# Attention by four heads and 256 queries, with value sums and denominators in four column tiles

**Profiler page.** One profiled execution on the slowest core, in us unless ns is written; L12 is line 12 of the kernel. 1 busy time (PEld: TensorE's weight loads), 2 busy tenths in 40 slices (PEclk: granted clock), 3 DMA queues, 4 the chain that ended last, 5 costly groups with the idle time before them and its releaser, 6 DMA issues.

```text
span 577.2 us, 12563 instructions; the slowest of 8 cores (571.9 to 577.2 us)
## 1 busy us (share of the span) xinstructions
PE 533.3 (92%) x4545; PEld 246.6 (43%) x4545; DVE 259.8 (45%) x409; ACT 344.7 (60%) x482; POOL 178.6 (31%) x207
## 2 busy tenths in 40 slices
PE   1789899899899999999999999999999999999986
PEld 1344444444344444444444443444444444444443
DVE  5420356655455444333333255635444354443562
ACT  2452556665666665667767666767666575665151
POOL 1210355232121201110112143653535535343351
PEclk9989999999999999999999999999999999999999
DMA  8899900111122110100005464222122221111103
GB/s 180 193 170 163 150 1 2 39 37 37 38 56 56 37 38 1 37 2 2 1 2 79 70 139 81 74 74 68 43 74 76 73 76 74 41 72 40 70 2 145
DMA packets 18077, 37.73 MB, mean 65 GB/s; under 512 B 3401, under 2 KB 9569, under 8 KB 18017
## 3 DMA queue, kind: packets, MB, share of 16 engines
q1 hardware_dynamic: 7601, 26.31, 14.3%
q0 software_dynamic: 10416, 10.62, 13.3%
HBM read 39.15 MB, written 8.39 MB: 82 GB/s over the span
## 4 chain that ended last, share of the span: by engine, by line
PE 77%; ACT 6%; issue 6%; DVE 6%; DMA 4%; DVEq 0%; ACTq 0%; POOL 0%; SPq 0%; POOLq 0%
PE fb L594 36%; PE sc L672 12%; PE pv_o L690 9%; PE pv_d L694 8%; PE sc L597 6%; ACT p_sb L838 4%; PE fb L597 3%; DMA wv<-wqkv 2%; DMA k_fm<-x 1%; DVE stats L719 1%; DVE stats L720 1%; DMA x_in<-x 1%; PE fb L655 1%; ACT xn_b L816 1%; PE fb L643 1%
## 5 line engine op out<-in xcount | busy, mean ns | idle before, releaser
L838 ACT ACTIVATE p_sb<-sc 128x1024 bf16<-128x1024 f32 (+1 forms) x320 | 268.1, 891 | 119.9 <-PE sc L672 119.7
L565 POOL TENSOR_TENSOR p_sb<-p_sb,tri_sb 128x256 bf16<-128x256 bf16 x128 | 87.6, 696 | 281.2 <-ACT p_sb L838 280.2
L690 PE MATMUL pv_o<-p_sb,v_sb 128*64 128x512 bf16 (+3 forms) x640 | 111.4, 349 | 2.5 <-POOL p_sb L565 1.6
L694 PE MATMUL pv_d<-p_sb,ones 128*64 128x512 bf16 (+3 forms) x640 | 109.2, 347 | 0.0
L672 PE MATMUL sc<-qa,k_fm 64*128 64x512 bf16 (+3 forms) x640 | 91.6, 349 | 14.5 <-ACT p_sb L838 11.6
L594 PE MATMUL fb<-wv,xnt 128*64 128x512 bf16 x608 | 76.1, 383 | 1.3 <-DVE wq L793 0.9
L583 POOL TENSOR_TENSOR wq<-wq,bfn_bc 128x512 f32<-128x512 f32 x32 | 40.9, 1300 | 75.1 <-DVE xn_b L736 57.2
L594 PE MATMUL fb<-xnt,wk 128*64 128x512 bf16 x496 | 61.8, 383 | 0.9 <-DVE qa L771 0.9
L594 PE MATMUL fb<-xnt,wq 128*64 128x512 bf16 x496 | 60.9, 382 | 0.0
L672 PEld LDWEIGHTS sc<-qa,k_fm 64*128 64x128 bf16 x640 | 24.9, 93 | 77.0 <-issue 71.0
L690 PEld LDWEIGHTS pv_o<-p_sb,v_sb 128*64 128x64 bf16 x640 | 36.9, 110 | 33.8 <-issue 5.4
(11 more groups left out here) (83 smaller groups left out, 449.5 us busy)
## 6 DMA issues: line engine op xcount, KB each, us to landing
x_in<-x SPq DMA_DIRECT2D x22, 512.0 KB, 3.5
y<-wq SPq DMA_DIRECT2D x16, 512.0 KB, 2.6
xnt<-x SPq DMA_DIRECT2D x6, 512.0 KB, 3.7
k_fm<-x SPq DMA_DIRECT2D x4, 512.0 KB, 8.5
wq<-wqkv POOLq DMA_DIRECT2D x2, 1024.0 KB, 24.3
wk<-wqkv POOLq DMA_DIRECT2D x2, 1024.0 KB, 30.0
wq<-wffn POOLq DMA_DIRECT2D x1, 2048.0 KB, 17.6
wk<-wproj POOLq DMA_DIRECT2D x1, 2048.0 KB, 19.6
```

What stands on the lines that cost most here:

```text
L565: e.tensor_tensor(part, part, tri01[:].unsqueeze(1).broadcast_to((128, 2, 128)), ALU.mult).then_inc(s_mask, 1)
L690: e.matmul(pv_o[64 * hd:64 * hd + 64, off:512], v_sb[:, ki, (2 * p + hd) * 64:(2 * p + hd + 1) * 64], p_sb[:, n % P_BUFS, hd, off:512], st ...
L694: i = e.matmul(pv_d[64 * hd:64 * hd + 64, off:512], ones[:], p_sb[:, n % P_BUFS, hd, off:512], start=(ki == 0), stop=(ki == 4 * g + 3), ti ...
L838: e.activation(p_sb[:, n % P_BUFS, :, off:512], sc[:, n % 2, :, off:512], AF.Exp, bias=0.0, scale=0.125).then_inc(s_exp, 1)
```

**Starting point.**

| | before |
|---|---|
| time, median of 3 runs | 578.4 us (578.05 to 579.16) |
| profiled execution: its time, span of its slowest core | 578.71 us, 577.2 us |
| TensorE (PE) busy, matmuls | 533.3 us (92%), 4,545 |
| ScalarE (ACT) busy | 344.7 us (60%) |
| VectorE (DVE) busy | 259.8 us (45%) |
| GpSimd (POOL) busy | 178.6 us (31%) |
| PE busy from 250 to 350 us, from 350 to 450 us | 98.85 us, 98.23 us |
| PE busy from 520 to 577 us | 48.43 us |
| pv_o and pv_d matmuls of all shapes | 640 and 640 |
| pv_o and pv_d matmuls of 512 columns | 448 and 448 |

**Task.**

```python
x = x + attn(layernorm(x))      # 16 heads of 64, causal, with bqkv, Wproj, bproj
x = x + ffn(layernorm(x))       # x @ W.T + b + (x @ V_r) @ C.T, rank 32

q, k, v = split(x @ Wqkv + bqkv)
a = softmax(where(causal, q @ k.T / 8, -inf))
out = (a @ v) @ Wproj + bproj
```

**Modification.** Attention goes by four heads and 256 queries: a batch is two key blocks for two head pairs and half as many queries. The scores of a key block are four matmuls of 256 columns in two row tiles. A head has 32 rows of the result of its own: its 64 value columns are summed in two passes of 32 (d = 0, 1), side by side in one bank, and its denominator once, on the same 32 rows; each pass is four matmuls in four column tiles. The dense chains beside attention are cut in four column tiles as well. The copies of the sums and the reciprocals have two buffers. The value bias and the projection weight are loaded with their rows in the new order, the weight by eight transfers. The steps are dealt out anew: Q and K of the first two pairs in the head, the projection and feed-forward of a 256-row group as soon as it is complete, two tiles instead of four in the part behind attention, and the Ln and Exp of a normalisation apart from its statistics.

```diff
-    n = T - 4
+    n = T - 2
...
-    batches = [(g, p, b) for g in range(G) for p in range(NP) for b in range(2 * g + 2)]
+    B = T // 2
+    batches = [(g, q, b) for g in range(B) for q in range(NQ) for b in range(g + 1)]
...
+    opens = {w.end_of["P", t, 0] - 2 + half: place[t // 2, NQ - 1, t // 2] + 3 for t in range(T - 2) for half in range(2)}
...
-        while at < mid and (w.items[at][0] <= 2 * credit or j == len(batches) - 1):
+        while at < mid and opens.get(at, 0) <= j and (w.items[at][0] <= 2 * credit or j == len(batches) - 1):
...
                     if n_head <= n < n_mid:
-                        for c in (0, 64):
-                            i = e.matmul(bank(n)[c:c + 64, :], lhsT(kc)[:, c:c + 64], rhs(kc), start=(kc == 0),
+                        for c in range(0, 128, 32):
+                            i = e.matmul(bank(n)[c:c + 32, :], lhsT(kc)[:, c:c + 32], rhs(kc), start=(kc == 0),
                                          stop=(kc == KC - 1), tile_position=(0, c), skip_group_check=True)
...
-                    for hd in range(2):
-                        i = e.matmul(sc[:, n % 2, hd, off:512], k_fm[64 * hd:64 * hd + 64, p, ki * 128:(ki + 1) * 128],
-                                     qa[64 * hd:64 * hd + 64, p, g * 512 + off:(g + 1) * 512], start=True, stop=True,
-                                     tile_position=(64 * hd, 0), skip_group_check=True)
+                    for pp in range(2):
+                        for hd in range(2):
+                            i = e.matmul(sc[:, n % 2, hd, 256 * pp + off:256 * pp + 256],
+                                         k_fm[64 * hd:64 * hd + 64, 2 * q + pp, ki * 128:(ki + 1) * 128],
+                                         qa[64 * hd:64 * hd + 64, 2 * q + pp, g * 256 + off:(g + 1) * 256], start=True, stop=True,
+                                         tile_position=(64 * hd, 0), skip_group_check=True)
...
-                    for hd in range(2):
-                        e.matmul(pv_o[64 * hd:64 * hd + 64, off:512], v_sb[:, ki, (2 * p + hd) * 64:(2 * p + hd + 1) * 64],
-                                 p_sb[:, n % P_BUFS, hd, off:512], start=(ki == 0), stop=(ki == 4 * g + 3),
-                                 tile_position=(0, 64 * hd), skip_group_check=True)
-                    for hd in range(2):
-                        i = e.matmul(pv_d[64 * hd:64 * hd + 64, off:512], ones[:],
-                                     p_sb[:, n % P_BUFS, hd, off:512], start=(ki == 0), stop=(ki == 4 * g + 3),
-                                     tile_position=(0, 64 * hd), skip_group_check=True)
+                    for d in range(2):
+                        for h in range(4):
+                            e.matmul(pv_o[32 * h:32 * h + 32, d, off:256], v_sb[:, ki, 256 * q + 64 * h + 32 * d:256 * q + 64 * h + 32 * d + 32],
+                                     p_sb[:, n % P_BUFS, 2 * (h % 2) + h // 2, off:256], start=(ki == 0 and d == 0),
+                                     stop=(ki == 2 * g + 1), tile_position=(0, 32 * h), skip_group_check=True)
+                    if ki == 0 and m > 0:
+                        pe.wait_ge(s_ld, m)
+                    for h in range(4):
+                        i = e.matmul(pv_d[32 * h:32 * h + 32, off:256], ones[:],
+                                     p_sb[:, n % P_BUFS, 2 * (h % 2) + h // 2, off:256], start=(ki == 0), stop=(ki == 2 * g + 1),
+                                     tile_position=(0, 32 * h), skip_group_check=True)
```

More of the change, by code:

```diff
@@ L17 @@
 NP = H // 2
+NQ = H // 4
 DMA16 = 16
@@ L76, in ln_a, with ln_s, ln_r @@
         w.side("ST", t)
+        w.side("RS", t)
+    def ln_s(t):
+        w.side("ST", t)
+    def ln_r(t):
         w.side("RS", t)
@@ L121, in beside @@
     w.side("TB")
-    w.unit("Q", 0, 0)
-    w.unit("K", 0, 0)
+    for p in range(2):
+        w.unit("Q", 0, p)
+        w.unit("K", 0, p)
     head = len(w.items)
@@ L126, in beside @@
     w.side("LD", 9)
-    for p in range(1, NP):
+    for p in range(2, NP):
         w.unit("Q", 0, p)
@@ L143, in beside @@
             if nxt < T and k % each == 0:
-                ln_a(nxt + k // each)
+                ln_s(nxt + k // each)
             if nxt < T and k % each == 1:
+                ln_r(nxt + k // each)
+            if nxt < T and k % each == 2:
                 ln_b(nxt + k // each)
@@ L157, in beside @@
             if chain == ("K", G - 1, NP - 1):
-                w.side("LWP")
+                w.side("LWP", 0)
                 for t in range(T + 3, T + 5):
@@ L163, in beside @@
             w.unit("WE", dc, oh)
+            if 0 < 2 * dc + oh < KC:
+                w.side("LWP", 2 * dc + oh)
     def stats(i):
@@ L171, in stats @@
             w.side("XB", i + 3, 1)
-        ln_a(T + i)
+        ln_s(T + i)
     def norm(i):
@@ L191, in beside @@
     w.unit("P", 1, 0)
+    ln_r(T)
     norm(0)
@@ L195, in beside @@
     w.unit("HT", 0)
+    ln_r(T + 1)
     for i in range(2, n):
@@ L201, in beside @@
         ffn(i - 2, 0)
+        ln_r(T + i)
         w.unit("HT", i - 1)
         ffn(i - 2, 1)
+    norm(n - 1)
+    mid = len(w.items)
     ffn(n - 2, 0)
-    norm(n - 1)
+    w.unit("HT", n - 1)
     ffn(n - 2, 1)
[L207 to L210, removed]
     w.unit("P", n, 0)
@@ L213, in beside @@
     stats(n)
+    ln_r(T + n)
     w.unit("P", n + 1, 0)
+    norm(n)
     w.unit("P", n + 1, 1)
-    norm(n)
     stats(n + 1)
-    w.unit("P", n + 2, 0)
+    ln_r(T + n + 1)
+    ffn(n - 1, 0)
     w.unit("HT", n)
-    w.unit("P", n + 2, 1)
     norm(n + 1)
-    stats(n + 2)
-    w.unit("P", n + 3, 0)
+    ffn(n - 1, 1)
+    ffn(n, 0)
     w.unit("HT", n + 1)
[L225 to L229, removed]
     ffn(n, 1)
-    norm(n + 3)
     ffn(n + 1, 0)
-    w.unit("HT", n + 3)
     ffn(n + 1, 1)
-    for i in (n + 2, n + 3):
-        ffn(i, 0)
-        ffn(i, 1)
     return w, head, mid
@@ L244, in schedule @@
     units = w.numbered()
-    batches = [(g, p, b) for g in range(G) for p in range(NP) for b in range(2 * g + 2)]
+    B = T // 2
+    batches = [(g, q, b) for g in range(B) for q in range(NQ) for b in range(g + 1)]
     place = {x: j for j, x in enumerate(batches)}
-    weight = [sum(0.1 + 0.23 * (4 - max(0, ki - 4 * g)) + (0.3 if ki >= 4 * g else 0.0) for ki in (2 * b, 2 * b + 1))
-              for g, p, b in batches]
-    weight = [x + (0.5 if b == 1 else 0.0) for x, (g, p, b) in zip(weight, batches)]
+    weight = [sum(0.1 + 0.46 * (2 - max(0, ki - 2 * g)) + (0.3 if ki >= 2 * g else 0.0) for ki in (2 * b, 2 * b + 1))
+              for g, q, b in batches]
+    weight = [x + (0.3 if j > 1 and batches[j - 2][2] == batches[j - 2][0] else 0.0) for j, x in enumerate(weight)]
     done = [0.0]
@@ L256, in schedule @@
     due = [(len(batches), mid)]
-    for g in range(G):
+    for tb in range(G):
         for p in range(NP):
[L259 to L263, removed]
+            if tb > 0 or p > 1:
+                due.append((max(place[2 * tb, p // 2, 0] - 2, 0), w.end_of["Q", tb, p]))
+                due.append((max(place[2 * tb, p // 2, 2 * tb] - 2, 0), w.end_of["K", tb, p]))
+        if tb > 1:
+            due.append((place[2 * tb, 0, 2 * tb] - 1, w.end_of["V", tb, 3, 1]))
+    opens = {w.end_of["P", t, 0] - 2 + half: place[t // 2, NQ - 1, t // 2] + 3 for t in range(T - 2) for half in range(2)}
     steps = [step for _, step in w.items[:head]]
@@ L270, in schedule @@
     for j, batch in enumerate(batches):
-        g, p, b = batch
+        g, q, b = batch
         first[batch] = n
         for ki in (2 * b, 2 * b + 1):
-            steps.append(("S", n, g, p, ki))
+            steps.append(("S", n, g, q, ki))
             n += 1
@@ L285, in schedule @@
         if j > 0:
-            g0, p0, b0 = batches[j - 1]
+            g0, q0, b0 = batches[j - 1]
             for ki in (2 * b0, 2 * b0 + 1):
-                steps.append(("PV", first[batches[j - 1]] + ki % 2, g0, p0, ki))
-            if b0 == 2 * g0 + 1:
-                steps.append(("NE", NP * g0 + p0, g0, p0))
+                steps.append(("PV", first[batches[j - 1]] + ki % 2, g0, q0, ki))
+            if b0 == g0:
+                steps.append(("NE", NQ * g0 + q0, g0, q0))
         if j > 1:
[L292 to L295, removed]
+            g0, q0, b0 = batches[j - 2]
+            if b0 == g0:
+                steps.append(("NM", NQ * g0 + q0, g0, q0))
+    assert at == mid
+    g, q, b = batches[-1]
     for ki in (2 * b, 2 * b + 1):
-        steps.append(("PV", first[batches[-1]] + ki % 2, g, p, ki))
-    steps.append(("NE", NP * g + p, g, p))
-    steps.append(("NM", NP * g + p, g, p))
+        steps.append(("PV", first[batches[-1]] + ki % 2, g, q, ki))
+    steps.append(("NE", NQ * g + q, g, q))
+    steps.append(("NM", NQ * g + q, g, q))
     steps += [step for _, step in w.items[at:]]
     before_attention = sum(1 for s in steps[:head] if s[0] == "U" and s[3])
-    after_attention = sum(1 for s in steps[:steps.index(("NE", NP * g + p, g, p))] if s[0] == "U" and s[3])
```

(98 more changed lines are left out.)

13 lines of the change are left out of this document (8 added, 5 removed).

**After the run.** The kernel now needs 5.9% less time.

The kernel took 544.1 us (median of four runs, 542.38 to 546.98), beside 578.2 us for the kernel before on the same chip: a ratio of 0.9411, 95% interval 0.9378 to 0.9444, that is 34 us less. Some executions of any version have the cores of a die at a lower granted clock and take longer; they are left out of all times and ratios here.

What follows compares the result with a forecast made beforehand. TensorE was taken to bound the kernel in the attention stage. 578.4 - 20 (value sums and denominators) - 3 (turns) - 4 (end) = 551 us, put at 553 for new waits; 8 in 10 between 543 and 573.

Steps and rivals of the forecast that it cites:

- The size of that term: Value sums and denominators in attention: three passes for four save 29 us, of which 20 us remain after issue limits.
- the 128-column steps: The 32 attention steps of 128 columns gain nothing, as one matmul with its load per 27 ns was the fastest shown.
- The way to a slower kernel: Small attention matmuls with loads issue at 40 ns, not 27: 138 us instead of 116, time about 594 us; slower 0.14.
- New waits: In the crowded first batches: the forecast goes from 551 to 553 us for them.
- The part behind attention: At the end, four tiles wait in turn for ScalarE's normalisation; two move under attention, giving about 4 us.
- Turns: Column to row tiles and back costs about 0.2 us a batch; 144 batches instead of 160 save 3 us.
- the dense chains cost nothing in four tiles: Dense chains keep 512 columns and need a matmul every 53 ns, easily issued.

Runs made afterwards that it cites:

- the whole old list: Kernel after, with the projection, feed-forward and normalisation steps ordered as before: four tiles behind attention, Ln and Exp right behind their statistics; 562.3 us.

**Why the prediction was right, and where its terms were not.**

The prediction was 553 us, 543 to 573, with faster at 0.83. The kernel took 544.1 us: the direction and the mechanism were right, and two large terms were missing. That the time fell inside the range, 1 us from its lower end, is partly luck, for the two have opposite signs: with the moved Ln and Exp put back the kernel took 557.7 us, and with the projection weight in one transfer (its rows then do not match, the work is the same) it took 535.5 us, below the range.

**Main cause.** TensorE limits the attention stage, and the change takes a quarter of the columns out of its value and denominator stream: three passes for four. A full block of 131,072 scores went from 0.43 to 0.33 us, and with a fourth pass put back alone the kernel took 565.5 us, 21.4 us more. That is the largest part of the 34 us.

**The size of that term** was forecast as 20 us, near the 21.4 measured, but by the wrong way, so that the two agree is luck. I held back 9 of 29 us because a matmul with its load might not issue faster than every 27 ns, and said that the 128-column steps would gain nothing. In fact a pass of four 256-column matmuls takes 0.11 us with nothing lost, and two passes of 128 columns, eight matmuls, take 0.11 us: 14 ns each on average. The way to a slower kernel (40 ns a matmul, 594 us) did not come. What kept the 29 us from being paid out is not the issue: about 2 us are waits for exponentials that a longer stream hides (2.4 us without the fourth pass, 0.3 us with it), and the other 5 to 6 us were not isolated.

**The first missing term** is Ln and Exp of the second normalisation, moved a few steps behind its statistics. I listed this part of the diff and gave it no price. With it put back alone the kernel took 557.7 us, 13.6 us more: ScalarE, in order, stood (in one place for 3.81 us, 2.6 of them with scores ready) before a 0.29 us Ln whose variance VectorE had not finished, and TensorE waited 14.3 us in all for exponentials instead of 2.4. The trace of the kernel before had the sign: score matmuls waited 11.6 us for exponentials, on an engine busy 60% of the time, which itself stood 52.9 us in all before the Ln:

```profile
L808 ACT ACTIVATE ln_t<-mv,eps_t 128x1 f32<-128x1 f32 x32 | 9.4, 295 | 52.9 <-DVE mv L724 52.9
```

I read ScalarE's busy share as slack; an engine that is busy two thirds of the time, as here in the attention stage, can still be late, if its list holds it up. The 13.6 us is the price of the old place in the new kernel, not what the move won against the kernel before. Behind 320 us, score matmuls waited 4.4 us for exponentials in the kernel before, 1.4 us in the kernel after, and 13.3 us with the Ln put back. TensorE's shorter stream would have laid ScalarE's lateness bare; moving the Ln kept that part of the gain from being lost.

**New waits** in the first batches were given 2 us against the change. There the waits shrank: up to 200 us, those of score matmuls for exponentials went from 5.3 to 0.6 us. The loss came elsewhere, and is **the second missing term**: the projection weight, whose rows had to be reordered, came by eight scattered transfers, which cost 8.6 us in idle time and in a stretch at half clock (with one transfer in plain order the kernel took 535.5 us). On seven of the eight cores TensorE stood 4.1 us there, on the slowest 2.9 us, for a copy of VectorE's that came late behind a multiply of 4.0 to 5.1 us (0.68 us with one transfer); the slowest core then waited 1.85 us for the weight itself, which landed 28.9 us after the first issue. I had the edit before me and took it for neutral.

**The part behind attention** was forecast at 4 us. It measures 4.6 us (18.2 us for the whole old list put back, less 13.6 us for the Ln), uncertain by some 4 us; the profiles before and after show 3.2 us fewer waits there.

**Turns** were forecast at 3 us. Nothing measured them alone; all that was left of the change when the fourth pass, the old list and the one transfer were put back together is 6.7 us, with an interval of 2.5 to 9.3 us. That the dense chains cost nothing in four tiles was right; that they would have cost 9.4 us had they stayed in two tiles of 64 beside value matmuls in four of 32 was not seen.

The parts measured singly: 21.4 + 13.6 + 4.6 - 8.6 + 6.7 = 37.7 us, beside 34.1 to 34.8 us in all. The 3 us more are the overlap: singly the large parts are worth 31.0 us, put back together 28.1 us. As the 6.7 us is what that run left over, the sum closes by itself and confirms no single part.

**What to carry to other kernels.**

Where TensorE is the limit, count the columns of each pass and fill all four column tiles; keep neighbouring matmuls in tiles of one shape, since each change of shape costs 0.12 us here. A tiny instruction that needs another engine's result belongs a few steps later in an in-order list, behind work that is ready: look for an engine that is half idle and still makes others wait. And a new layout has to be paid for where its weights are loaded: see when the last part lands, and what else runs slower until then.

**What the runs showed of the hardware that was not expected.**

- Matmuls with a load each started every 14 ns on average: eight of 128 columns in 0.11 us in four column tiles (400.45 to 400.56 us). The Trainium skill gives, in TensorE: Matmul & The Clock Gate, Back-to-back issue gap, an issue floor of about 25 ns between matmuls of 1 to 64 columns; in this trace matmuls in different column tiles go below it.
- During the eight scattered transfers, TensorE stood still without a wait that the profile shows: 6.6 us in the middle of a denominator pass, in the run with the fourth pass, while the DMA engines were 90% and more busy in most of the gap.

```profile
324.21 0.23 PE L718 MATMUL pv_d<-p_sb,ones 128*32 128x128 bf16 x3
...
331.01 0.37 PE L718 MATMUL pv_d<-p_sb,ones 128*32 128x128 bf16 x5 [6.58 <-issue]
```

  Three other cores of that run stop at the same matmul, behind the third of the eight, for 1.6 to 2.0 us. A stop at one place of the program would fit instructions that came late through the same DMA engines, but no run isolated it.
- In the same stretch of the kernel after, VectorE's multiply of the sums with the reciprocals took 3.98 us on the slowest core and 5.1 us on the other seven, beside a median of 0.68 us, while GpSimd ran 7.84 us of additions. With one transfer instead of eight, it took 0.68 us on every core, in the midst of 8.3 us of the same additions. So the additions beside it do not by themselves make it long; what does was not isolated.
